# Where and how the last group's degree sums are formed, which banks its rounds go to, and how its stores are cut

## The chip, the cores and the metric

One core of a Trainium2 chip. The metric is the device time of one execution in microseconds, as the median of several runs; a profile of one execution is read beside it. TensorE (PE) multiplies, VectorE (DVE) and ScalarE (ACT) work elementwise, GpSimd (POOL) likewise, and SyncE (SP) issues the DMAs.

## The reference

`x` is 8192 x 128, `adj` is 8192 x 8192, both f32.

```
def _L0_gnn_ref(X, H):
    msg = jnp.matmul(H.T, X)
    inv_deg = 1.0 / H.sum(axis=0)
    inv_deg = jnp.where(jnp.isinf(inv_deg), 0.0, inv_deg)
    return msg * inv_deg[:, None]
h = jnp.maximum(_layernorm(x, axis=-1), 0.0)
x = x + _L0_gnn_ref(h, adj)
```

So each column of `adj` gives one row of the output: the weighted sum of the rows of `h`, divided by the column's own sum, its degree, and added to that row of `x`.

## The kernel before

The 8192 columns of `adj` are worked in four groups of 2048, that is 16 blocks of 128 columns. Within a group the 8192 rows are taken in 64 tiles of 128 rows: four tiles at the head, then ten iterations of six. A tile is a DMA of 1 MB into one of six buffers `adj_raw`; SyncE issues them all in order.

A group's blocks are of two kinds. Of the last three groups' 16 blocks, 12 are split: ScalarE rounds them to `adj_hi` (L351), VectorE subtracts to get `adj_lo` (L531), and TensorE makes three products for each of three banks (`multiply_split`, L720: nine products of 512 columns in a tile), into the banks 0 to 2, with `h` as the weights, so that the sums stand with the features along the partitions. The other four blocks are whole: TensorE multiplies them in f32 with `adj_raw` as the weights (`multiply_whole`, L696, two instructions for each), with a column of ones beside `h`, so that the degrees come out with the sums (banks 3 and 4). In a tile the whole blocks come first, then the nine split products.

The degrees of the split blocks are added up over the tiles elementwise: GpSimd adds the first four blocks in `deg_pool` (L274), VectorE the other eight in the banks 5 and 6 (L549). VectorE's last addition of a group (L546) puts the sums into `deg_dve` in SBUF. What is left is a sum over the 128 partitions. For the groups 0 to 2 it is done while the next group is under way: TensorE turns each block through the identity (`turn_degrees`, L751) into bank 7, one turn behind each of some products, and ScalarE copies it with an accumulator, which sums the row (L393). For the last group it is done in the last tile: behind each of the first six products `between_last` has TensorE multiply two degree blocks by a column of ones (`sum_degrees`, L763, two instructions for each block), into 12 columns of bank 7.

The split sums have to be turned too. A round is four blocks, one bank: ScalarE copies the bank to SBUF (`copy_split`, L381), TensorE turns its four blocks (`turn_block`, L778), and VectorE multiplies each block by the inverse degrees and adds `x` (`finish_block`, L573). In a group's last tile the nine products run bank by bank, so that bank 0 is final after three. In the last group, round 0 is turned after the sixth product, rounds 1 and 2 after the last.

At the end of the kernel VectorE does, in this order: wait for the whole sums, invert their degrees (L581, L564, L566, L568) and finish the four whole blocks; wait for the degree columns, invert them (L596 and the same three lines), and finish the rounds 0, 1 and 2. SyncE stores the four whole blocks (L250), then each round when it is finished (L255), 256 KB each, and waits for all stores.

Of the kernel before, what the change touches and what calls it, by code (L numbers as in the profile page):

```python
# [7 lines left out]
ALU = mybir.AluOpType  # L8
# [4 lines left out]
P = 128  # L13
# [16 lines left out]
def build_gnn_kernel(nc: bass.Bass, x: bass.AP, adj: bass.AP, out: bass.AP):  # L30
# [30 lines left out]
    def round_blocks(g, r):  # L61
        return range(r * PER_ROUND, min((r + 1) * PER_ROUND, SPLIT[g]))
# [14 lines left out]
    with ExitStack() as ctx:  # L77
        def sb(name, shape, dt=F32):
            return ctx.enter_context(nc.sbuf_tensor(name, shape, dt))

        def sem(name):
            return ctx.enter_context(nc.semaphore(name))
# [12 lines left out]
        split_sums = sb("split_sums", [P, MAX_COLS])  # L95
        whole_sums = sb("whole_sums", [P, WHOLE_BANKS, max(PER_BANK) * SUM_W])
        identity = sb("identity", [P, P])
        one = sb("one", [P, 1])
        stats = sb("stats", [P, RAW, 6])
        moments = sb("moments", [P, RAW, 2])  # L100
        var_eps = sb("var_eps", [P, RAW])
# [20 lines left out]
        pool_added = sem("pool_added")  # L122
        multiplied = sem("multiplied")
        whole_final = sem("whole_final")
        degrees_final = sem("degrees_final")
        degrees_read = sem("degrees_read")
        degrees_turned = sem("degrees_turned")
        split_final = sem("split_final")
# [1 line left out]
        split_copied = sem("split_copied")  # L130
        turned = sem("turned")
        round_finished = sem("round_finished")
        whole_finished = sem("whole_finished")
        constants_set = sem("constants_set")
        ones_set = sem("ones_set")
# [51 lines left out]
        def whole_bank_sums(g):  # L187
            return sums[:, WHOLE_BANK0:WHOLE_BANK0 + WHOLE_BANKS, 0:PER_BANK[g] * SUM_W]

        def degree_columns(g):  # L190
            return sums[:, TURN_BANK, 0:SPLIT[g]]

        def degree_sums(g):
            flat = sums[:, DEGREE_BANK0:DEGREE_BANK0 + 2, :].rearrange("p b c -> p (b c)")
            return flat[:, 0:split_cols(g) - pool_cols(g)]

        def turn_bank(g, r):

            return TURN_BANK if g < GROUPS - 1 else (DEGREE_BANK0, DEGREE_BANK0 + 1, SPLIT_BANK0)[r]

        @block.sync
        def _(sp):
            def load_adj(g, i, k):
                s = slot(g, i, k, RAW)
                sp.dma_start(adj_raw[:, s, :],  # L205
                             adj_tiles[:, tile_of(i, k), g * GROUP_COLS:(g + 1) * GROUP_COLS]
                             ).then_inc(adj_landed[s], 16)

            def reload(g, i, k0, k1):
                for k in range(k0, k1):  # L210

                    wait_back(sp, multiplied, g, i, k, RAW)
                    wait_back(sp, deg_added, g, i, k, RAW)
                    wait_back(sp, pool_added, g, i, k, RAW)
                    load_adj(g, i, k)

            def load_x(n):
                rows = slice(x_parts[n], x_parts[n + 1])
                sp.dma_start(x_sb[:, rows, :], x_tiles[:, rows, :]).then_inc(x_landed[n], 16)  # L219

            load_x(0)
            reload(0, None, 0, 1)
            load_x(1)
            reload(0, None, 1, 3)
            load_x(2)
            reload(0, None, 3, HEAD)
            reload(0, 0, 0, RAW // 2)
            load_x(3)
            reload(0, 0, RAW // 2, RAW)
            reload(0, 1, 0, RAW)  # L230
            for n, (i0, i1) in enumerate(x_stretches):
                load_x(4 + n)
                with sp.Fori(i0, i1) as i:
                    reload(0, i, 0, RAW)
            for g in range(1, GROUPS):
                reload(g, None, 0, HEAD)
                with sp.Fori(0, 4) as i:
                    reload(g, i, 0, RAW)

                sp.wait_ge(whole_finished, g)  # L240
                sp.wait_ge(round_finished, ROUNDS * g)
                sp.dma_start(out_tiles[:, (g - 1) * BLOCKS:g * BLOCKS, :],
                             x_sb[:, (g - 1) * BLOCKS:g * BLOCKS, :]).then_inc(stored, 16)
                with sp.Fori(4, ITERS) as i:
                    reload(g, i, 0, RAW)

            t0 = (GROUPS - 1) * BLOCKS
            sp.wait_ge(whole_finished, GROUPS)
            t1 = t0 + SPLIT[GROUPS - 1]
            sp.dma_start(out_tiles[:, t1:, :], x_sb[:, t1:, :]).then_inc(stored, 16)  # L250
            for r in range(ROUNDS):
                sp.wait_ge(round_finished, ROUNDS * (GROUPS - 1) + r + 1)
                blocks = round_blocks(GROUPS - 1, r)
                rows = slice(t0 + blocks.start, t0 + blocks.stop)
                sp.dma_start(out_tiles[:, rows, :], x_sb[:, rows, :]).then_inc(stored, 16)  # L255
            sp.wait_ge(stored, 16 * (GROUPS + ROUNDS))

        @block.gpsimd
        def _(pool):
# [26 lines left out]

            nc.gpsimd.memset(identity[:, :], 0.0).then_inc(constants_set, 1)
            nc.gpsimd.memset(minus_half[:, :], -0.5).then_inc(constants_set, 1)
            nc.gpsimd.memset(one[:, :], 1.0).then_inc(ones_set, 1)
            pool.wait_ge(constants_set, 2)  # L290
            nc.gpsimd.affine_select(out=identity[:, :], in_=identity[:, :], compare_op=ALU.not_equal,
                                    fill=1.0, base=0, pattern=[[-1, P]],
# [170 lines left out]
        def _(dve):  # L463
# [123 lines left out]

            def inverse_split(g):
                def reciprocals(to):
                    if g < GROUPS - 1:  # L590
                        dve.wait_ge(degrees_read, ROUNDS * (g + 1))
                        degrees = deg_sums[:, 0:SPLIT[g]]
                    else:
                        dve.wait_ge(degrees_final, 1)
                        degrees = degree_columns(g)
                    step(nc.vector.reciprocal(to, degrees.rearrange("p (b j) -> p b j", b=1)))  # L596

                inverse(reciprocals, 0, 1, SPLIT[g])

            def finish_round(g, r):  # L600
                dve.wait_ge(turned, ROUNDS * g + r + 1)
                for j, b in enumerate(round_blocks(g, r)):
                    last = finish_block(g, b, sums[:, turn_bank(g, r), j * P:(j + 1) * P])
                last.then_inc(round_finished, 1)

            def finish_during(g, t):
# [65 lines left out]
                iteration(g, ITERS - 1)  # L672

            g = GROUPS - 1
            dve.wait_ge(whole_final, GROUPS)
            finish_whole(g, whole_bank_sums(g))
            inverse_split(g)
            for r in range(ROUNDS):
                finish_round(g, r)

# [1 line left out]
        def _(pe):  # L682
# [57 lines left out]
            def turn_degrees(g, r, j):  # L740
                if j == 0 and r == 0:
                    pe.wait_ge(deg_added, (g + 1) * TILES)
                    pe.wait_ge(pool_added, (g + 1) * TILES)
                    if g > 0:

                        pe.wait_ge(round_finished, ROUNDS * g)
                if j == 0 and r > 0:

                    pe.wait_ge(degrees_read, ROUNDS * g + r)
                b = round_blocks(g, r)[j]  # L750
                mm = nc.tensor.transpose(sums[:, TURN_BANK, j * P:(j + 1) * P], degree_block(g, b),  # L751
                                         identity[:, :])
                if b == round_blocks(g, r)[-1]:
                    mm.then_inc(degrees_turned, 1)

            def sum_degrees(j):

                g = GROUPS - 1
                if j == 0:
                    pe.wait_ge(deg_added, (g + 1) * TILES)  # L760
                    pe.wait_ge(pool_added, (g + 1) * TILES)
                    pe.wait_ge(round_finished, ROUNDS * g)
                mm = nc.tensor.matmul(degree_columns(g)[:, j:j + 1], degree_block(g, j), one[:, :],  # L763
                                      start=True, stop=True, skip_group_check=True)
                if j == SPLIT[g] - 1:
                    mm.then_inc(degrees_final, 1)

            def turn_block(g, r, j):
                b = round_blocks(g, r)[j]
# [13 lines left out]
            def finish_between(g, t):  # L783
# [5 lines left out]
                        turn_block(g, (t - 10) // 4, j)  # L789
                return between  # L790

            def between_last(j):
                if 2 * j < SPLIT[GROUPS - 1]:
                    for d in range(2 * j, 2 * j + 2):
                        sum_degrees(d)
                if j == 5:
                    for d in range(PER_ROUND):
                        turn_block(GROUPS - 1, 0, d)

            pe.wait_ge(ones_set, 3)  # L800
            for _ in range(WARM_UP):
                mm = nc.tensor.matmul(sums[:, TURN_BANK, 0:P], identity[:, :], identity[:, :],
                                      start=True, stop=True, skip_group_check=True)
            for g in range(GROUPS):
                for k in range(HEAD):
                    multiply(g, None, k, first=(k == 0),
                             between=finish_between(g - 1, k) if g > 0 else nothing)
                i0 = 0
                if g > 0:
                    i0 = 3  # L810
                    for i in range(i0):
                        for k in range(RAW):
                            multiply(g, i, k, between=finish_between(g - 1, HEAD + RAW * i + k))
                with pe.Fori(i0, ITERS - 1) as i:
                    for k in range(RAW):
                        multiply(g, i, k)
                for k in range(RAW - 1):
                    multiply(g, ITERS - 1, k)
                multiply(g, ITERS - 1, RAW - 1, last=True,
                         between=between_last if g == GROUPS - 1 else nothing)  # L820

# [28 lines left out]
```

## Time and profile before

| what | us |
|---|---|
| median of 3 runs | 796.5 (796.42 to 798.26) |
| the profiled execution's own time | 797.73 |
| its span, from the first to the last instruction | 796.0 |
| TensorE busy in it | 784.9 |
| VectorE busy in it | 767.1 |
| mean granted TensorE clock | 1.00 |

A row of a timeline gives the start in us from the span's start, the length, the engine, the line and the operation, the tile written and the tiles read, and how many instructions were merged. Tiles are counted from 0 in a group; the last is tile 63. A release in brackets names what ended the engine's idle time just before.

### The profile page before, as it was taken

How to read it: one execution, taken by the hardware profiler on the slowest of the kernel's cores; microseconds unless marked ns; L12 is line 12 of the kernel's file. 1: busy time of each engine (PE TensorE's matmuls, PEld its weight loads, DVE VectorE, ACT ScalarE, POOL GpSimd, SP SyncE). 2: the span in 40 equal slices, each digit the busy share in tenths (PEclk: the TensorE clock that was granted, in tenths of full speed). 3: DMA queues.
4: the chain of work that ended last, by engine and by line, in shares of the span. 5: the costliest groups of instructions: out<-in, count | busy, mean ns of one | idle time of the engine just before them, and what ended most of it. 6: DMA issues, size and time to landing. Idle time of an engine off the chain costs nothing.

```text
span 796.0 us, 14973 instructions
## 1 busy us (share of the span) xinstructions
PE 784.9 (99%) x4756; PEld 693.1 (87%) x4756; DVE 767.1 (96%) x681; ACT 525.0 (66%) x859; POOL 578.5 (73%) x285
## 2 busy tenths in 40 slices
PE   8899999999999999999999999999999999999997
PEld 7799999999888888888888888888888888888886
DVE  6999999998999999999999999999999999999996
ACT  3998888876675655665576656655667655656652
POOL 3545454433476889999959669999996768999993
PEclk9999999999999999999999999999999999999999
DMA  9999999999999999999999999999999999999981
GB/s 339 403 402 361 368 349 336 352 343 333 350 346 350 340 374 360 370 354 368 357 345 341 338 332 402 364 373 354 351 360 334 345 335 359 392 370 354 361 314 53
DMA packets 51758, 277.23 MB, mean 348 GB/s; under 512 B 4304, under 2 KB 18384, under 8 KB 18960
## 3 DMA queue, kind: packets, MB, share of 16 engines
q1 hardware_dynamic: 51728, 276.84, 95.3%
q8 instruction: 17, 0.28, 0.1%
q14 instruction: 13, 0.11, 0.0%
HBM read 272.63 MB, written 4.19 MB: 348 GB/s over the span
## 4 chain that ended last, share of the span: by engine, by line
PE 89%; DVE 5%; issue 2%; DMA 2%; SPq 1%; ACT 0%; DVEq 0%; ACTq 0%
PE sums L720 59%; PE sums L696 30%; DVE sums L549 2%; DMA adj_raw<-in_adj_dram 2%; SPq L205 1%; DVE adj_lo L531 1%; DVE x_sb L573 1%; PE sums L751 0%; PE sums L778 0%; SPq L219 0%; ACT adj_hi L351 0%; PE sums L763 0%; DVE inv_finite L566 0%; ACT h_all L320 0%; DVE inv_deg L596 0%
## 5 line engine op out<-in xcount | busy, mean ns | idle before, releaser
L274 POOL TENSOR_TENSOR deg_pool<-deg_pool,adj_raw 128x512 f32<-128x512 f32 (+1 forms) x252 | 545.5, 2165 | 151.9 <-DMA adj_raw<-in_adj_dram 63.9
L351 ACT ACTIVATE adj_hi<-adj_raw 128x1536 fp32r<-128x1536 f32 (+1 forms) x256 | 366.9, 1433 | 252.2 <-PE sums L720 232.3
L531 DVE TENSOR_TENSOR adj_lo<-adj_raw,adj_hi 128x1536 fp32r<-128x1536 f32 (+1 forms) x256 | 441.4, 1724 | 12.7 <-ACT adj_hi L351 10.4
L720 PE MATMUL sums<-adj_hi,h_fixed 128*128 128x512 f32 (+1 forms) x1536 | 411.4, 401 | 0.7 <-ACT h_fixed L356 0.6
L696 PEld LDWEIGHTS sums<-h_all,adj_raw 128*128 128x128 f32 x2304 | 291.9, 191 | 23.2 <-issue 3.4
L720 PEld LDWEIGHTS sums<-adj_hi,h_fixed 128*128 128x128 f32 x1536 | 265.6, 189 | 43.4 <-ACT h_fixed L356 1.0
L696 PE MATMUL sums<-h_all,adj_raw 128*128 (+1 forms) x2304 | 298.6, 275 | 4.1 <-ACT adj_hi L351 4.0
L549 DVE TENSOR_TENSOR sums<-adj_raw,sums 128x1024 f32<-128x1024 f32 x248 | 302.2, 1218 | 0.0
L720 PE MATMUL sums<-adj_lo,h_fixed 128*128 128x512 f32 (+1 forms) x768 | 211.7, 382 | 0.2 <-DVE adj_lo L531 0.2
L720 PEld LDWEIGHTS sums<-adj_lo,h_fixed 128*128 128x128 f32 x768 | 139.9, 188 | 29.3 <-DVE adj_lo L531 0.6
L356 ACT ACTIVATE h_fixed<-h_all 128x256 fp32r (+1 forms) x256 | 101.8, 402 | 0.8 <-DVE h_all L521 0.8
L281 POOL TENSOR_TENSOR rstd<-var_eps,minus_half 128x6 f32<-128x6 f32 x10 | 15.8, 1583 | 41.2 <-DVE var_eps L515 37.7
L337 ACT ACTIVATE h_all<-x_sb,shift,rstd (+1 forms) x60 | 24.1, 480 | 0.0
L328 ACT ACTIVATE h_all<-x_sb,neg_mean (+1 forms) x48 | 18.5, 388 | 0.0
L320 ACT ACTIVATE h_all<-x_sb (+1 forms) x48 | 14.1, 296 | 0.0
L521 DVE TENSOR_TENSOR h_all<-h_all,h_rounded 128x768 f32 (+2 forms) x11 | 10.7, 971 | 3.4 <-ACT h_rounded L343 3.4
L573 DVE SCALAR_TENSOR_TENSOR x_sb<-sums,inv_used,x_sb 128x128 f32<-128x128 f32 x50 | 13.9, 341 | 0.1
L381 ACT ACTIVATE split_sums<-sums 128x512 f32<-128x512 f32 (+1 forms) x12 | 6.3, 580 | 9.0 <-PE sums L720 9.0
L778 PE MATMUL sums<-identity,split_sums 128*128 128x128 f32 x46 | 11.1, 273 | 0.3 <-ACT split_sums L381 0.3
L393 ACT ACTIVATE deg_seen<-sums 128x128 f32<-128x128 f32 x34 | 8.9, 276 | 3.3 <-PE sums L751 3.3
L284 POOL TENSOR_TENSOR shift<-neg_mean,rstd 128x6 f32<-128x6 f32 x10 | 10.2, 1023 | 0.8
L271 POOL COPY deg_pool<-adj_raw 128x512 f32<-128x512 f32 (+1 forms) x4 | 5.5, 1365 | 6.2 <-DVE deg_dve L546 3.8
(48 smaller groups left out, 118.8 us busy)
## 6 DMA issues: line engine op xcount, KB each, us to landing
adj_raw<-in_adj_dram SPq DMA_DIRECT2D x256, 1024.0 KB, 5.9
out_dram<-x_sb SPq DMA_DIRECT2D x3, 1024.0 KB, 8.6
x_sb<-in_x_dram SPq DMA_DIRECT2D x3, 768.0 KB, 13.6
out_dram<-x_sb SPq DMA_DIRECT2D x4, 256.0 KB, 2.3
x_sb<-in_x_dram SPq DMA_DIRECT2D x1, 384.0 KB, 7.8
x_sb<-in_x_dram SPq DMA_DIRECT2D x1, 256.0 KB, 2.8
x_sb<-in_x_dram SPq DMA_DIRECT2D x1, 0.5 KB, 9.5
```

The lines of the kernel that those rows point to most:

```text
L274: nc.gpsimd.tensor_tensor(part, part, adj_cols, ALU.add).then_inc(pool_added, 1)
L281: nc.gpsimd.tensor_tensor(rstd[:, :], var_eps[:, :], minus_half[:, :], ALU.pow).then_inc(rstd_ready, 1)
L320: last = nc.scalar.activation(h_all[:, t0 + k, 0:D], x_sb[:, t0 + k, :], ACT.Copy, accum_out=row_sum[:, k:k + 1])
L328: last = nc.scalar.activation(h_all[:, t0 + k, 0:D], x_sb[:, t0 + k, :], ACT.Square, bias=neg_mean[:, k:k + 1], accum_out=square_sum[:, k: ...
L337: last = nc.scalar.activation(h_all[:, t0 + k, 0:D], x_sb[:, t0 + k, :], ACT.Relu, bias=shift[:, k:k + 1], scale=rstd[:, k:k + 1])
L351: nc.scalar.activation(adj_hi[:, s, 0:split_cols(g)], adj_raw[:, slot(g, i, k, RAW), 0:split_cols(g)], ACT.Copy).then_inc(hi_ready, 1)
L356: nc.scalar.activation(h_fixed[:, slot(g, i, k, RING), :, :], h_parts[:, tile_of(i, k), :, 0:D], ACT.Copy).then_inc(fixed_ready, 1)
L531: nc.vector.tensor_tensor(adj_lo[:, s, 0:cols], adj_raw[:, raw, 0:cols], adj_hi[:, s, 0:cols].bitcast(F32), ALU.subtract).then_inc(lo_read ...
L549: nc.vector.tensor_tensor(part, adj_cols, part, ALU.add).then_inc(deg_added, 1)
L573: return nc.vector.scalar_tensor_tensor(out=x_sb[:, rows, :], in0=total, scalar=inv_used[:, b:b + 1], in1=x_sb[:, rows, :], op0=ALU.mult, ...
L696: mm = nc.tensor.matmul(sums[:, WHOLE_BANK0 + j // PER_BANK[g], w:w + SUM_W], adj_raw[:, raw, c:c + P], h_all[:, t, 0:SUM_W], start=first ...
L720: mm = nc.tensor.matmul(sums[:, SPLIT_BANK0 + b, 0:w], weights, moving[:, s, c:c + w], start=first and p == 0, stop=last and p == 2, skip_ ...
```

## The change

The degree blocks of the last group are turned like those of the other groups, in its last but one tile (tile 62): behind the fourth, fifth and sixth product of that tile's split products stand four turns each, into the banks 7, 5 and 6. A first turn waits for VectorE's and GpSimd's last addition of the group, those of tile 63. VectorE, not ScalarE, sums each bank's four turned blocks with one reduction (128 x 512 to 128 x 4), inverts the degrees, and then finishes the whole blocks. The degree products of the last tile, the column `one` and its memset go. The last rounds are turned into the split sums' own banks 0, 1 and 2 instead of 5, 6 and 0. Each round is stored in two halves of two blocks, 128 KB, the first when its two blocks are finished.

```
-            return TURN_BANK if g < GROUPS - 1 else (DEGREE_BANK0, DEGREE_BANK0 + 1, SPLIT_BANK0)[r]
+            return TURN_BANK if g < GROUPS - 1 else SPLIT_BANK0 + r
+        def degree_bank(g, r):
+            return TURN_BANK if g < GROUPS - 1 else (TURN_BANK, DEGREE_BANK0, DEGREE_BANK0 + 1)[r]
...
             for r in range(ROUNDS):
-                sp.wait_ge(round_finished, ROUNDS * (GROUPS - 1) + r + 1)
                 blocks = round_blocks(GROUPS - 1, r)
-                rows = slice(t0 + blocks.start, t0 + blocks.stop)
-                sp.dma_start(out_tiles[:, rows, :], x_sb[:, rows, :]).then_inc(stored, 16)
-            sp.wait_ge(stored, 16 * (GROUPS + ROUNDS))
+                for j in range(0, len(blocks), 2):
+                    if j + 2 < len(blocks):
+                        sp.wait_ge(half_finished, r + 1)
+                    else:
+                        sp.wait_ge(round_finished, ROUNDS * (GROUPS - 1) + r + 1)
+                    rows = slice(t0 + blocks[j], t0 + blocks[j] + 2)
+                    sp.dma_start(out_tiles[:, rows, :], x_sb[:, rows, :]).then_inc(stored, 16)
+            sp.wait_ge(stored, 16 * (GROUPS + 2 * ROUNDS))
...
-            nc.gpsimd.memset(one[:, :], 1.0).then_inc(ones_set, 1)
...
                     last = finish_block(g, b, sums[:, turn_bank(g, r), j * P:(j + 1) * P])
+                    if g == GROUPS - 1 and j == 1:
+                        last.then_inc(half_finished, 1)
                 last.then_inc(round_finished, 1)
...
             g = GROUPS - 1
+            for r in range(ROUNDS):
+                dve.wait_ge(degrees_turned, ROUNDS * g + r + 1)
+                blocks = round_blocks(g, r)
+                turned_degrees = sums[:, degree_bank(g, r), 0:len(blocks) * P]
+                nc.vector.tensor_reduce(deg_sums[:, blocks.start:blocks.stop],
+                                        turned_degrees.rearrange("p (j c) -> p j c", c=P),
+                                        mybir.AxisListType.X, ALU.add).then_inc(degrees_read, 1)
+            inverse_split(g)
             dve.wait_ge(whole_final, GROUPS)
             finish_whole(g, whole_bank_sums(g))
-            inverse_split(g)
             for r in range(ROUNDS):
                 finish_round(g, r)
...
-            def sum_degrees(j):
-                g = GROUPS - 1
-                if j == 0:
-                    pe.wait_ge(deg_added, (g + 1) * TILES)
-                    pe.wait_ge(pool_added, (g + 1) * TILES)
-                    pe.wait_ge(round_finished, ROUNDS * g)
-                mm = nc.tensor.matmul(degree_columns(g)[:, j:j + 1], degree_block(g, j), one[:, :],
-                                      start=True, stop=True, skip_group_check=True)
...
+            def between_last_but_one(j):
+                if 3 <= j < 3 + ROUNDS:
+                    for d in range(len(round_blocks(GROUPS - 1, j - 3))):
+                        turn_degrees(GROUPS - 1, j - 3, d)
+
             def between_last(j):
-                if 2 * j < SPLIT[GROUPS - 1]:
-                    for d in range(2 * j, 2 * j + 2):
-                        sum_degrees(d)
                 if j == 5:
                     for d in range(PER_ROUND):
                         turn_block(GROUPS - 1, 0, d)
...
-                    multiply(g, ITERS - 1, k)
+                    multiply(g, ITERS - 1, k,
+                             between=between_last_but_one if g == GROUPS - 1 and k == RAW - 2 else nothing)
```

For the groups 0 to 2 `turn_degrees` keeps its waits on `degrees_read` between rounds; the last group's turns, which go to three banks, have none.

## Rows read from the trace of the kernel before

**Rows 1.** The page's busy times: busy us, share of the span, instructions.

```profile
PE 784.9 (99%) x4756; PEld 693.1 (87%) x4756; DVE 767.1 (96%) x681; ACT 525.0 (66%) x859; POOL 578.5 (73%) x285
```

**Rows 2.** The chain that ended last, 784 us on: start us, us, what.

```profile
785.15 0.23 PE sums L720
785.38 0.34 PE sums L763 x4
785.72 0.34 PE sums L720
...
788.77 0.35 PE sums L763 x4
789.15 0.24 DVE inv_deg L596
...
792.19 1.03 DVE x_sb L573 x4
```

**Rows 3.** TensorE's timeline, tiles 62 and 63 and the turns behind them.

```profile
781.96 1.62 PE L720 MATMUL sums<-adj_hi,h_fixed 128*128 128x512 f32 x6
...
784.09 1.05 PE L696 MATMUL sums<-h_all,adj_raw 128*128 128x129 f32 x8
784.90 0.48 PE L720 MATMUL sums<-adj_hi,h_fixed 128*128 128x512 f32 x1
...
786.25 0.48 PE L720 MATMUL sums<-adj_lo,h_fixed 128*128 128x512 f32 x1
...
788.29 0.47 PE L720 MATMUL sums<-adj_lo,h_fixed 128*128 128x512 f32 x1
...
789.36 0.70 PE L720 MATMUL sums<-adj_hi,h_fixed 128*128 128x512 f32 x2
789.90 0.40 PE L720 MATMUL sums<-adj_lo,h_fixed 128*128 128x512 f32 x1
790.14 0.60 PE L778 MATMUL sums<-identity,split_sums 128*128 128x128 f32 x4
790.99 0.66 PE L778 MATMUL sums<-identity,split_sums 128*128 128x128 f32 x4 [0.25 <-ACT split_sums L381]
```

**Rows 4.** VectorE's timeline, 774 us on.

```profile
781.59 1.22 DVE L546 TENSOR_TENSOR deg_dve<-adj_raw,sums 128x1024 f32<-128x1024 f32 x1
785.18 0.18 DVE L581 RECIPROCAL inv_deg<-sums 128x4 f32<-128x4 f32 x1 [2.38 <-PE sums L696]
...
786.00 1.13 DVE L573 SCALAR_TENSOR_TENSOR x_sb<-sums,inv_used,x_sb 128x128 f32<-128x128 f32 x4
789.15 0.23 DVE L596 RECIPROCAL inv_deg<-sums 128x12 f32<-128x12 f32 x1 [2.02 <-PE sums L763]
...
790.03 3.19 DVE L573 SCALAR_TENSOR_TENSOR x_sb<-sums,inv_used,x_sb 128x128 f32<-128x128 f32 x12
```

**Rows 5.** TensorE's timeline, a tile with four turns of group 0.

```profile
215.78 0.48 PE L720 MATMUL sums<-adj_hi,h_fixed 128*128 128x512 f32 x1
...
218.40 0.83 PE L696 MATMUL sums<-h_all,adj_raw 128*128 128x129 f32 x6
```

**Rows 6.** GpSimd's timeline, 760 us on.

```profile
759.37 23.45 POOL L274 TENSOR_TENSOR deg_pool<-deg_pool,adj_raw 128x512 f32<-128x512 f32 x8
```

**Rows 7.** ScalarE's timeline, 786.5 us on.

```profile
786.83 0.60 ACT L381 ACTIVATE split_sums<-sums 128x512 f32<-128x512 f32 x1 [6.64 <-PE sums L720]
...
790.34 0.60 ACT L381 ACTIVATE split_sums<-sums 128x512 f32<-128x512 f32 x1 [0.93 <-PE sums L720]
```

**Rows 8.** VectorE: a group of the page, busy us and mean ns; its timeline at the start.

```profile
L549 DVE TENSOR_TENSOR sums<-adj_raw,sums 128x1024 f32<-128x1024 f32 x248 | 302.2, 1218 | 0.0
...
3.57 0.88 DVE L467 BATCH_NORM_STATS2 stats<-x_sb 128x6 f32<-128x128 f32 x4 [2.57 <-DMA x_sb<-in_x_dram]
```

**Rows 9.** The rounds' stores, L255: issue time in ns, and time to landing.

```profile
L255 SPq DMA_DIRECT2D out_dram<-x_sb x3: 372/372/394, 791.2 to 793.3; - x3
...
DMA to landing us min/median/max: 2.3/2.4/2.4
```

**Rows 10.** Busy time of the engines in a stretch; at the end PEclk, DMA share, GB/s.

```profile
792.00:795.50 3.50, 0.00 (x0) 0.00 (x0) 1.22 (x5) 0.00 (x0) 0.00 (x0) 1.00 0.79 225
```

More of the change, by code:

```diff
@@ L97, in build_gnn_kernel @@
         identity = sb("identity", [P, P])
-        one = sb("one", [P, 1])
         stats = sb("stats", [P, RAW, 6])
@@ L124, in build_gnn_kernel @@
         whole_final = sem("whole_final")
-        degrees_final = sem("degrees_final")
         degrees_read = sem("degrees_read")
@@ L132, in build_gnn_kernel @@
         round_finished = sem("round_finished")
+        half_finished = sem("half_finished")
         whole_finished = sem("whole_finished")
@@ L188, in whole_bank_sums @@
             return sums[:, WHOLE_BANK0:WHOLE_BANK0 + WHOLE_BANKS, 0:PER_BANK[g] * SUM_W]
-        def degree_columns(g):
-            return sums[:, TURN_BANK, 0:SPLIT[g]]
         def degree_sums(g):
@@ L589, in reciprocals @@
                 def reciprocals(to):
[L590 to L596, printed above, removed]
+                    dve.wait_ge(degrees_read, ROUNDS * (g + 1))
+                    step(nc.vector.reciprocal(to, deg_sums[:, 0:SPLIT[g]].rearrange("p (b j) -> p b j",
+                                                                                    b=1)))
                 inverse(reciprocals, 0, 1, SPLIT[g])
@@ L746, in turn_degrees @@
                         pe.wait_ge(round_finished, ROUNDS * g)
-                if j == 0 and r > 0:
+                if j == 0 and r > 0 and g < GROUPS - 1:
                     pe.wait_ge(degrees_read, ROUNDS * g + r)
                 b = round_blocks(g, r)[j]
-                mm = nc.tensor.transpose(sums[:, TURN_BANK, j * P:(j + 1) * P], degree_block(g, b),
+                mm = nc.tensor.transpose(sums[:, degree_bank(g, r), j * P:(j + 1) * P], degree_block(g, b),
                                          identity[:, :])
@@ L754, in turn_degrees @@
                     mm.then_inc(degrees_turned, 1)
-            def sum_degrees(j):
-                g = GROUPS - 1
-                if j == 0:
-                    pe.wait_ge(deg_added, (g + 1) * TILES)
-                    pe.wait_ge(pool_added, (g + 1) * TILES)
-                    pe.wait_ge(round_finished, ROUNDS * g)
-                mm = nc.tensor.matmul(degree_columns(g)[:, j:j + 1], degree_block(g, j), one[:, :],
-                                      start=True, stop=True, skip_group_check=True)
-                if j == SPLIT[g] - 1:
-                    mm.then_inc(degrees_final, 1)
             def turn_block(g, r, j):
@@ L798, in between_last @@
                         turn_block(GROUPS - 1, 0, d)
-            pe.wait_ge(ones_set, 3)
+            pe.wait_ge(ones_set, 2)
             for _ in range(WARM_UP):
```

## Prediction

> **What bounds the kernel now.** I read the page first, for its busy shares. TensorE is busy for 784.9 of 796.0 us [rows 1], so through the body nothing but TensorE's own order of work counts, and the body is the same before and after. What can move lies in the last tiles, where the engines hand over one by one, so I read the chain of waits from 784 us on next. It runs along TensorE through the last tile, in turn 0.34 us for a product and 0.34 us for the two degree columns of L763 behind it, until 789.12 us; there it passes to VectorE, which inverts the degrees and then runs its finishing blocks without a gap that matters to 793.22 us [rows 2]. The reader should see that the rounds' sums are not what the rounds wait for: VectorE waits for the degrees.
>
> Third, the timelines. TensorE's [rows 3] shows a product beginning every 0.23 us in a plain tile but every 0.68 us (0.34 and 0.34 in [rows 2]) while two degree columns stand behind each: the last tile's nine products, which start at 784.90 us, have their last at 789.90. VectorE's [rows 4] shows it free from 782.81 us (781.59 and 1.22) to 785.18, and again from 787.13 to 789.15. The first hole is where the change puts its new work.
>
> **What goes.** Twelve degree columns in the last tile, six pairs, at 0.68 - 0.23 = 0.45 us each: 2.7 us of TensorE time between the last tile's start and its last product. The memset of one column at the start falls on GpSimd, long before the first tile; nothing.
>
> **What comes on TensorE.** Twelve turns in the last but one tile (tile 62). Such turns stand in the trace for group 0, one behind each of four products: that tile's products reach from 215.78 to 218.40, 2.62 us [rows 5], against 2.13 us (781.96 to 784.09) for a plain tile [rows 3]. That is 0.49/4 = 0.12 us a turn. Four in a bunch behind a degree pair in the last tile: 788.29 to 789.90 is 1.61 us for three products' pitch of 0.69, one pair at 0.45, and so 0.47 for four turns, the same 0.12. Twelve cost 1.41 us. Ends: nothing hidden is 0.12 each; 0.10 each would be 0.2 us less.
>
> The turns also bring a wait: the fourth product of tile 62 begins near 781.96 + 0.31 + 0.46 = 782.73 us, so the first turn is due near 783.05, and it waits for VectorE's and GpSimd's last addition of the group. These end at 782.81 [rows 4] and 759.37 + 23.45 = 782.82 us [rows 6]. The slack is 0.2 us, so I cost the wait at nothing. Behind it on TensorE would stand everything left of the kernel, so each microsecond by which GpSimd came later than this would go straight into the end.
>
> With 1.41 us more, the last tile's whole-column products end so that VectorE's work at 785.18 becomes possible at 786.59, and its split products start at 784.90 + 1.41 = 786.31. They then run at the plain pitch: third product at 786.85, sixth at 787.54. ScalarE's copy of round 0 began 0.58 us after the third product's start and takes 0.60 us (786.25, 786.83) [rows 3, 7], and the turn follows 0.05 us behind a copy (790.94 and 790.99): turns of round 0 from 788.00 us, where TensorE could have had them at 787.86. So 0.14 us is lost waiting for ScalarE, a cover that the degree products gave before. The four turns are done 0.60 to 0.66 us after their start [rows 3]: 788.65. The seventh product starts at 788.39, the ninth at 788.93 (0.54 for the two steps as from 789.36 to 789.90); round 1 turned by 789.77; ScalarE copies round 2 from 789.37 (0.44 after the ninth, as 789.90 to 790.34) to 789.97, and round 2 is turned by 790.68.
>
> **What comes on VectorE.** Three reductions, each 128 x 512 elements out of PSUM. The trace has no reduction. Bounds: an addition with a PSUM operand takes 1218 ns for 1024 columns, half of it 0.61 us; four statistics over 128 columns take 0.88 us in all [rows 8], which is the dearest nearby way to read 512 columns down to a few values. I take 0.61, since one instruction, not four, sets up the read. Turned degrees arrive at about 783.68, 784.38 and 785.08 us (0.70 apart: four turns and a product), so the reductions end near 785.7, and the inverse, 790.03 - 789.15 = 0.88 us [rows 4], near 786.58. Finishing the whole columns can begin at 786.59: the two meet, and the inverse has left the path. At 0.88 a reduction the inverse would end at 787.34, 0.75 us late. The Trainium skill speaks against this edit: "VectorE: DVE Perf Modes", Rules for kernel authors, calls a reduction on the hot path the slowest VectorE operation and says to restructure, and its errata section gives a PSUM read 120 cycles plus one per element at 0.96 GHz. By that a reduction would be 0.66 us, an estimate, and the end some 0.15 us later than by the row.
>
> Whole columns: 787.13 - 785.18 = 1.95 us [rows 4], to 788.54. Round 0 is there at 788.68. Twelve blocks take 3.19 us as before; round 1 makes them wait 0.08. VectorE ends at 791.93 instead of 793.22: **1.29 us earlier**. Ends: 791.73 (no waits at all), and with turns at 0.10 another 0.2 earlier, so 1.7; 792.48 with the dear reduction, so 0.74.
>
> **The stores.** The last store now carries 128 KB. It was 2.4 us from issue to landing [rows 9], and the three last stores kept the DMA engines busy 0.79 x 3.5 / 3 = 0.92 us each [rows 10]. Half the bytes save 0.46 us if the transfer shrinks with them, nothing if it is all fixed. I take 0.46, because the share of the DMA engines is near full for the whole 0.92 us, as bytes are. SyncE issues six instead of three at 0.37 us [rows 9], against a pair of blocks every 0.53 us (3.19/6): it keeps up. "DMA: Bandwidth & Descriptors", Anatomy of one DMA, in the Trainium skill holds that some 2 us of a small transfer are fixed, most of it the write's receipt, and the rest bytes at 436 GB/s (its fit is for transfers issued from GpSimd): that would give back only 0.30 us, an estimate, and an end 0.16 us later than by the row.
>
> **Sum.** 1.29 + 0.46 = 1.75 us off the span of 796.0: 794.25. The profiled execution took 797.73 us, 1.2 above the median of the runs, 796.5; taking the same 1.75 from the median gives 794.75, so 794.8. About 0.3% (2.4 us) is what a measurement of this kernel can tell from no change, and I expect to stay inside it.
>
> **Rivals.**
> 1. The reductions take over the path (0.88 us each). For it: VectorE and TensorE meet within 0.01 us in my sum, so any excess goes into the end. Against: one long instruction has been cheaper by the column than four short ones. Gain 0.74 + 0.46 = 1.2: 795.3.
> 2. The small stores save nothing at the end: gain 1.29, 795.2. Both together: 0.74, 795.8.
> 3. The other side: each two-block store occupies the DMA engines as long as a four-block one, 0.92 us. Stores then queue: the first pair is ready at 788.68 + 0.53 = 789.2, and with 2.4 - 0.92 = 1.5 us around the transfers the last lands at 789.2 + 1.5 + 6 x 0.92 = 796.2, where it landed at 793.25 + 2.4 = 795.65: 0.55 us slower, 797.05. It decides from 0.83 us a store upward. Against it: the engines are busy nearly in full during a store.
> 4. GpSimd's spans are rough. If its last addition ended 2.4 us later than shown, tile 62 would wait 2.2 us and eat more than the gain; it needs over 4.3 us to be slower by 0.3%. Against: its eight last additions stand close behind one another at the tiles' pace.
> 5. All terms at their good ends: 1.7 + 0.46 = 2.15, 794.35; only with the spread of the runs does that pass 0.3%.
>
> **Chances.** My sum 0.57; rivals 1 and 2 together 0.24; rival 3 0.04; rival 4 0.03 (about 0.02 of it past 0.3%); rival 5 0.12. The runs before differ by up to 1.8 us among themselves, so half of rival 5 and a tenth of my sum may be measured past 0.3%: faster 0.12. Slower by over 0.3%: 0.03, from rivals 3 and 4. Within: 0.85. The range reaches from rival 5 (794.35) less half a microsecond of spread to rivals 1 and 2 together (795.8) with 0.8 of spread: 793.9 to 796.6. The likeliest case's own range is 794.3 to 795.2.
>
> **What would show it.** In the profile after: no gap ahead of the first turns in tile 62, and that tile's nine products 1.4 us longer than a plain tile; the last tile's split products some 2.7 us shorter; reductions near 0.6 us, ended before the whole columns' sums are final; no idle time of VectorE between the whole columns and the last block over 0.2 us; its last block near 791.9 us; the last store landing under 2 us after issue. I am wrong if the first turn stands waiting for an addition, if the finishing of the whole columns begins well after TensorE released it, or if the stores queue.

## The result and the profile after

The changed kernel takes 795.39 us in the median of nine executions, the kernel before 797.47 beside it: a ratio of 0.9977, interval 0.9967 to 0.9986, so 1.8 us (1.1 to 2.6) less: a gain, but inside the 0.3% that I called no change. One execution of the nine, at a mean clock of 0.655, is left out of the ratio and of the counts below. The profiled execution has a span of 793.4 us and took 795.22.

The two spans differ by 2.6 us, but 1.2 of that is no work of the change (e3 below): the body reaches tile 62's split products at 780.76 instead of 781.96 [rows 3]. To compare the ends I count from that product's start. The tail is the time from there to the end of the span, 14.0 us before and 12.7 after (793.4 - 780.76); "last block" is the end of VectorE's last row counted from there, 11.26 before (793.22 - 781.96) and 9.97 after.

TensorE's timeline of the changed kernel, tiles 62 and 63 and the turns, to be read against [rows 3]:

```profile
780.76 1.17 PE L729 MATMUL sums<-adj_hi,h_fixed 128*128 128x512 f32 x4
781.77 0.60 PE L760 MATMUL sums<-identity,deg_pool 128*128 128x128 f32 x4
782.13 0.48 PE L729 MATMUL sums<-adj_hi,h_fixed 128*128 128x512 f32 x1
782.44 0.60 PE L760 MATMUL sums<-identity,deg_dve 128*128 128x128 f32 x4
...
784.25 1.06 PE L705 MATMUL sums<-h_all,adj_raw 128*128 128x129 f32 x8
785.06 0.71 PE L729 MATMUL sums<-adj_hi,h_fixed 128*128 128x512 f32 x2
...
786.75 0.66 PE L775 MATMUL sums<-identity,split_sums 128*128 128x128 f32 x4
787.16 0.71 PE L729 MATMUL sums<-adj_hi,h_fixed 128*128 128x512 f32 x2
787.70 0.39 PE L729 MATMUL sums<-adj_lo,h_fixed 128*128 128x512 f32 x1
...
788.78 0.66 PE L775 MATMUL sums<-identity,split_sums 128*128 128x128 f32 x4 [0.25 <-ACT split_sums L384]
```

Tile 62's nine products now reach from 780.76 to 784.25, 3.49 us against 2.13; the last tile's from 785.06 to the ninth at 787.70, 2.64 us against 5.00. VectorE's timeline, against [rows 4]:

```profile
780.40 1.22 DVE L549 TENSOR_TENSOR deg_dve<-adj_raw,sums 128x1024 f32<-128x1024 f32 x1
782.41 2.03 DVE L681 TENSOR_REDUCE deg_sums<-sums 128x4 f32<-128x512 f32 x3 [0.79 <-PE sums L760]
784.47 0.23 DVE L594 RECIPROCAL inv_deg<-deg_sums 128x12 f32<-128x12 f32 x1
...
785.15 0.17 DVE L571 TENSOR_TENSOR inv_used<-inv_clamped,inv_finite 128x12 f32<-128x12 f32 x1
785.41 0.18 DVE L584 RECIPROCAL inv_deg<-sums 128x4 f32<-128x4 f32 x1
785.82 0.17 DVE L567 TENSOR_SCALAR inv_clamped<-inv_deg 128x4 f32<-128x4 f32 x1 [0.23 <-DVE inv_deg L584]
...
786.42 4.31 DVE L576 SCALAR_TENSOR_TENSOR x_sb<-sums,inv_used,x_sb 128x128 f32<-128x128 f32 x16
```

The reader should see one unbroken row of sixteen finishing blocks where [rows 4] has four, a hole of 2 us, and twelve. The holes that are left are one of 0.79 us ahead of the reductions and one of 0.23 within an inverse. The three reductions, which that timeline shows as one row, by themselves (duration in ns, first and last start):

```profile
L681 DVE TENSOR_REDUCE deg_sums<-sums x3: 691/691/692, 782.4 to 783.7; 128x4 f32<-128x512 f32 x3
```

The halved stores of the changed kernel, L259, against [rows 9] (issue time in ns, first and last start, time to landing):

```profile
L259 SPq DMA_DIRECT2D out_dram<-x_sb x6: 388/418/452, 788.1 to 790.8; - x6
...
DMA to landing us min/median/max: 1.9/2.1/2.3
```

The engines' windows of the changed kernel over the stores (at the end PEclk, DMA share, GB/s), against [rows 10]:

```profile
788.90:792.20 3.30, 0.54 (x4) 0.30 (x4) 1.83 (x8) 0.00 (x0) 0.00 (x0) 1.00 0.99 285
```

SyncE's last instructions by their source line (duration in ns, first and last start), in the changed kernel:

```profile
L77 SPq COMPARE_BRANCH  x1: 38/38/38, 792.7 to 792.7; - x1
L77 SPq DRAIN  x1: 93/93/93, 793.1 to 793.1; - x1
```

And in the kernel before:

```profile
L77 SPq COMPARE_BRANCH  x1: 38/38/38, 795.6 to 795.6; - x1
L77 SPq DRAIN  x1: 7/7/7, 795.7 to 795.7; - x1
```

The seven stores now follow one another without a break (share 0.99 where [rows 10] has 0.79). The last landing frees SyncE's branch 1.9 us after the last issue (790.8 and 792.7) instead of 2.3 (793.3 and 795.6), but the drain behind the branch comes 0.4 us later instead of 0.1.

### The profile page after: what moved, and what is told of

Same layout as the page of the kernel before. It is cut to its first block, busy times and chain, and to the rows that moved or that the text cites. A ratio compares the mean times of both kernels' runs of the same rounds, so it can differ in the third digit from the quotient of the medians.

```text
span 793.4 us, 14954 instructions
## 1 busy us (share of the span) xinstructions
PE 784.8 (99%) x4744; PEld 693.0 (87%) x4744; DVE 771.7 (97%) x684; ACT 524.8 (66%) x859; POOL 575.0 (72%) x284
## 4 chain that ended last, share of the span: by engine, by line
PE 89%; DVE 3%; DMA 3%; issue 2%; ACT 1%; SPq 0%; ACTq 0%; DVEq 0%
PE sums L729 59%; PE sums L705 29%; DMA adj_raw<-in_adj_dram 3%; DVE sums L552 2%; DVE adj_lo L534 1%; DVE x_sb L576 1%; PE sums L760 1%; ACT adj_hi L354 0%; PE sums L775 0%; ACT h_all L331 0%; ACT h_all L340 0%; SPq L205 0%; ACT h_fixed L359 0%; SPq L219 0%; ACT h_all L323 0%
## 5 line engine op out<-in xcount | busy, mean ns | idle before, releaser
L323 ACT ACTIVATE h_all<-x_sb (+1 forms) x48 | 14.1, 295 | 0.0
```

What stands on the lines that cost most here:

```text
L323: last = nc.scalar.activation(h_all[:, t0 + k, 0:D], x_sb[:, t0 + k, :], ACT.Copy, accum_out=row_sum[:, k:k + 1])
```

## The experiments

The experiments were timed in three series (e1 to e4; e5 to e8; e9 to e11), each beside the kernel before; that gave 92 executions of it. Tails are from one profile each, to 0.1 us. The last column counts the executions whose mean granted TensorE clock is 0.997 or under.

| kernel | tail, last block us | median (lowest) us | ratio, interval | executions at a mean clock of 0.997 or under |
|---|---|---|---|---|
| before | 14.0, 11.26 | 796.96 to 797.59 by series (796.36) | | 29 of 92 |
| changed | 12.7, 9.97 | 795.39 (795.05) | 0.9977 (0.9967 to 0.9986) | 0 of 8 |
| e1 turns only | 12.7, 9.97 | 795.40 (795.02) | 0.9976 (0.9966 to 0.9986) | 0 of 11 |
| e2 stores only | 15.1, 12.47 | 797.85 (796.33) | 1.0002 (0.9992 to 1.0012) | 4 of 11 |
| e3 one kept | 12.7, 9.97 | 795.45 (795.27) | 0.9978 (0.9968 to 0.9987) | 0 of 10 |
| e4 inverse last | 13.2, 10.50 | 795.85 (795.75) | 0.9985 (0.9976 to 0.9994) | 0 of 11 |
| e5 last round halved | 12.6, 9.97 | 795.67 (795.25) | 0.9978 (0.9969 to 0.9987) | 1 of 11 |
| e6 turns early | 13.1, 10.42 | 795.85 (795.50) | 0.9986 (0.9977 to 0.9995) | 0 of 11 |
| e7 reduced twice | 13.3, 10.48 | 795.98 (795.67) | 0.9989 (0.9979 to 0.9999) | 0 of 11 |
| e8 wide columns | 14.1, 11.32 | 797.23 (796.61) | 1.0002 (0.9992 to 1.0012) | 0 of 11 |
| e9 two rounds halved | 12.6, 9.97 | 795.23 (794.85) | 0.9979 (0.9970 to 0.9988) | 0 of 11 |
| e10 columns back | 15.0, 12.33 | 797.72 (797.36) | 1.0018 (1.0009 to 1.0027) | 3 of 11 |
| e11 banks before | 12.7, 9.97 | 795.33 (794.96) | 0.9979 (0.9970 to 0.9988) | 0 of 11 |

**e1, the turns without the stores.** On the changed kernel:

```
-                for j in range(0, len(blocks), 2):
...
+                sp.wait_ge(round_finished, ROUNDS * (GROUPS - 1) + r + 1)
+                sp.dma_start(out_tiles[:, rows, :], x_sb[:, rows, :]).then_inc(stored, 16)
```

> The changed kernel, but the last rounds are stored whole, 256 KB each, as before. The tail is counted from the start of tile 62's split products to the end of the span: 14.0 us before, 12.65 after. Theory A (the degrees' new way gives 1.3 us at VectorE's last block, and the halved last store gives back almost nothing, because SyncE leaves its program later): VectorE's last block ends 9.97 us after the start of tile 62's split products as after, the last landing takes 2.35 us, SyncE's last branch is followed by its drain within 0.1 us, the tail is 12.75, and the time is within 0.2 us of the changed kernel's. Theory B (the halved stores give the 0.46 us of the prediction): tail 13.1, time 0.46 above the changed kernel's.

Theory A: tail and time are the changed kernel's. The whole measurable gain is the degrees'; the halved stores add nothing that can be measured.

**e2, the stores without the turns.** The reverse of e1, on the kernel before:

```
+                    if g == GROUPS - 1 and j == 1:
+                        last.then_inc(half_finished, 1)
...
+                for j in range(0, len(blocks), 2):
```

> The kernel before, with only the stores of the last rounds cut in halves of 128 KB. Theory A: VectorE's last block ends 11.26 us after the start of tile 62's split products as before; the last landing takes 1.9 us instead of 2.35, SyncE's drain follows its last branch 0.3 us later than before, and the tail is 13.85 to 13.95 instead of 14.0: no difference that can be measured. Theory B: tail 13.55, time 0.46 us under the kernel before.

No difference, as Theory A had it (1.0002); the executions at a mean clock above 0.997 have a median of 796.70 (7 of them), those of the kernel before in the same series 796.71 (20). But the profile does not have the tail that either theory gave: VectorE's last block came 1.21 us late. Windows of e2's profile (busy us of each engine, then PEclk, DMA share, GB/s):

```profile
783.80:787.90 4.10, 4.10 (x33) 3.84 (x32) 1.80 (x8) 0.75 (x2) 0.00 (x0) 1.00 0.21 60
787.90:791.30 3.40, 3.40 (x15) 2.77 (x15) 1.97 (x9) 1.04 (x2) 0.00 (x0) 0.50 0.17 48
```

VectorE's timeline of e2, its finishing of the rounds:

```profile
789.14 1.13 DVE L578 SCALAR_TENSOR_TENSOR x_sb<-sums,inv_used,x_sb 128x128 f32<-128x128 f32 x4 [0.17 <-PE sums L785]
791.21 2.16 DVE L578 SCALAR_TENSOR_TENSOR x_sb<-sums,inv_used,x_sb 128x128 f32<-128x128 f32 x8 [0.94 <-PE sums L785]
```

In this one profile, from 787.9 to 791.3 us, TensorE was granted a clock of 0.50, the lower of its two levels (1.2 instead of 2.4 GHz), right behind the 4.1 us in which the one-column products of L770 alternate with the split products. Its turns then came late, and VectorE waited 1.1 us for them. That is a cause that I had not thought of, and the columns on the clock in the table follow it up: in the kernel before, the 29 executions with a mean clock of 0.997 or under have a median of 798.08 us, the other 63 of 796.78. (An execution can also lose clock after TensorE's last row, where there is nothing left for it to slow down: in the changed kernel's profile the granted clock is 0.68 from 792.4 us on, behind TensorE's last row.)

**e3, the memset kept.** On the changed kernel:

```
+        one = sb("one", [P, 1])
...
+            nc.gpsimd.memset(one[:, :], 1.0).then_inc(ones_set, 1)
...
-            pe.wait_ge(ones_set, 2)
+            pe.wait_ge(ones_set, 3)
```

> The changed kernel, with the one-column tile and its memset at the start kept, which nothing reads, and TensorE's warm-up waiting for it. The body of the changed kernel's profile reached tile 62's split products at 780.76 us, that of before at 781.96. Theory A (that 1.2 us is the arrival of the first loads, which differs from run to run): time as the changed kernel's within 0.5 us, with any start of the first ScalarE rounding between 6.7 and 8.3 us. Theory C (the memset that went makes the start earlier and steadier): tile 62 at 782 again, and the time 1.2 us above the changed kernel's with runs that differ by over 2 us.

Theory A: 795.45 us, as the changed kernel, and with the memset its profile reaches tile 62's split products at 781.00, not 782. So the 1.2 us by which the two profiles differ ahead of tile 62 are no work of the memset. They are there where group 1 begins, at 210.81 us against 212.01, and e5's profile, also of a kernel with the change, reached tile 62 at 781.82.

**e4, the inverse behind the whole columns.** On the changed kernel:

```
-            inverse_split(g)
             dve.wait_ge(whole_final, GROUPS)
             finish_whole(g, whole_bank_sums(g))
+            inverse_split(g)
```

> The changed kernel, but VectorE inverts the split degrees after it has finished the whole columns, as before. Theory A (VectorE sets the end from the whole columns on, and the inverse's 0.88 us lie hidden ahead of them): VectorE's last block ends 0.8 to 0.9 us later, and so does the kernel. Theory D (TensorE's turns of the rounds set the end): the inverse falls into a wait for the turns, and the last block comes at most 0.3 us later.

Between the two: the last block 0.53 us later, the lowest time 0.7. VectorE's timeline of e4:

```profile
785.48 0.18 DVE L584 RECIPROCAL inv_deg<-sums 128x4 f32<-128x4 f32 x1 [0.91 <-PE sums L705]
...
786.29 1.13 DVE L576 SCALAR_TENSOR_TENSOR x_sb<-sums,inv_used,x_sb 128x128 f32<-128x128 f32 x4
787.33 0.22 DVE L594 RECIPROCAL inv_deg<-deg_sums 128x12 f32<-128x12 f32 x1
...
788.21 3.19 DVE L576 SCALAR_TENSOR_TENSOR x_sb<-sums,inv_used,x_sb 128x128 f32<-128x128 f32 x12
```

The inverse stands in VectorE's row here (787.33 to 788.21), and no wait for the turns follows, so Theory A's mechanism stands. Blocks and inverse take 5.11 us (786.29 to 791.40) against 4.31 for the sixteen blocks alone, 0.80 more. But the whole columns begin 0.07 us sooner (4.58 us after the start of tile 62's split products at 780.90, against 4.65), and their inverse takes 0.81 us instead of 1.01, since the hole of 0.23 is gone: 0.80 - 0.07 - 0.20 = 0.53.

**e5, only the last round halved.** On the changed kernel:

```
+                step = 2 if r == ROUNDS - 1 else len(blocks)
-                for j in range(0, len(blocks), 2):
+                for j in range(0, len(blocks), step):
...
```

> The changed kernel, but only the last round is stored in halves: four stores at the end instead of six, and a SyncE program shorter by two stores. Theory A (the six small stores lengthen SyncE's program, and its drain comes 0.4 us after its last branch instead of 0.1): last landing 1.9 us as with six, drain within 0.1 us of the branch, tail from tile 62's split products 12.3 us instead of 12.67, and the lowest time 0.35 us under the changed kernel's. Rival (the late drain comes with any landing of a small store): drain 0.4 us behind the branch, tail 12.67, no difference.

Half of Theory A held: the drain is back within 0.2 us of the branch, in the trace of e5:

```profile
L77 SPq COMPARE_BRANCH  x1: 38/38/38, 794.0 to 794.0; - x1
L77 SPq DRAIN  x1: 7/7/7, 794.2 to 794.2; - x1
```

The other half fell: no small store lands in under 2.2 us now, behind the 256 KB of round 1. What the drain gives, the landing takes.

**e9, rounds 1 and 2 halved.** As e5, with `step = 2 if r > 0 else len(blocks)`.

> The changed kernel, with round 0 stored whole and rounds 1 and 2 in halves: five stores at the end, one fewer than in the changed kernel, one more than with the last round alone halved. There the drain followed the branch at once, but the last landing took 2.2 us instead of 1.9, behind a store of 256 KB. Theory A (a place in SyncE's program that six stores pass and four do not gives the late drain; the last landing is short when no 256 KB store is just ahead): last landing 1.9 to 2.0 us; the drain either 0.1 us behind the branch, then the tail is 12.3 us from tile 62's split products and this is the shortest of all, or 0.4, then it is 12.67. Rival (stores of any cut end when the DMA engines have moved the last megabyte): tail 12.5 to 12.7 in either case.

The last store lands 2.0 us after its issue, the drain comes 0.2 us behind the branch (792.8 and 793.0), and then SyncE waits 0.4 us at the end where the changed kernel waits 0.2. The tail is 12.6, as the rival has it. This kernel has the lowest time of all, 794.85 us, 0.2 under the changed kernel's, and the intervals of the two overlap nearly whole: no version was found that is measurably better.

**e6, the degree turns two products earlier.** On the changed kernel:

```
-                if 3 <= j < 3 + ROUNDS:
-                    for d in range(len(round_blocks(GROUPS - 1, j - 3))):
+                if 1 <= j < 1 + ROUNDS:
+                    for d in range(len(round_blocks(GROUPS - 1, j - 1))):
```

> The changed kernel, with the degree turns two products earlier in tile 62, behind its second, third and fourth product. Theory A (the first turn waits for VectorE's last addition, which ends just where the turn now stands): the first turn begins where it does now, 1.0 us after the split products' start, two products come after it, and everything behind is 0.4 to 0.46 us later. By the prediction's slack of 0.2 us it would be 0.26 us later. Rival (the additions end earlier than the profile says, and the wait is empty): no difference.

Theory A: the first turn in the trace of e6 stands 0.96 us after the split products' start at 780.80, now behind a wait; in the changed kernel it is 1.01 us (780.76 to 781.77). The last block is 0.45 us later:

```profile
781.76 0.63 PE L760 MATMUL sums<-identity,deg_pool 128*128 128x128 f32 x4 [0.25 <-DVE deg_dve L549]
```

So the slack is 0.05 us (1.01 - 0.96) and not the 0.2 that I forecast: the turn begins 0.10 us behind the additions' end (781.66), a handover that I had left out. The profile names VectorE's addition as what the turn waits for; GpSimd's ends within 0.01 us of it in the changed kernel (781.63 and 781.62), so the two are not told apart.

**e7, one reduction more.** On the changed kernel:

```
+                if r == ROUNDS - 1:
+                    nc.vector.tensor_reduce(deg_seen[:, 0, 0:len(blocks)],
+                                            turned_degrees.rearrange("p (j c) -> p j c", c=P),
+                                            mybir.AxisListType.X, ALU.add)
```

> The changed kernel, with a fourth reduction, of the last turned bank into a tile that nothing reads, ahead of the third. A reduction took 0.69 us. Theory A (the inverse ends 0.03 us before the whole sums are final, so the reductions have no cover left): VectorE's last block and the end come 0.6 to 0.7 us later. Rival (VectorE waits for the turned rounds later on, which hides a late inverse): under 0.3 us later.

The last block is 0.51 us later and the lowest time 0.6: nearer to Theory A, so VectorE has next to no cover left ahead of the whole columns. The hole of 0.23 us has moved: in the trace of e7 it stands one instruction earlier, as 0.28 us ahead of the reciprocal.

```profile
786.26 0.18 DVE L584 RECIPROCAL inv_deg<-sums 128x4 f32<-128x4 f32 x1 [0.28 <-DVE inv_used L571]
```

One instruction more ahead of it, and it sits one instruction earlier in the order: that fits a place in VectorE's program better than a cost of the operation. In e6, where VectorE waits 0.55 us just ahead of the whole columns' inverse, the hole keeps its place and its 0.23 us. What it is, no run shows.

**e8, the kernel before with wide degree columns.**

```
-        one = sb("one", [P, 1])
+        one = sb("one", [P, 64])
...
-                mm = nc.tensor.matmul(degree_columns(g)[:, j:j + 1], degree_block(g, j), one[:, :],
+                mm = nc.tensor.matmul(sums[:, TURN_BANK, j:j + 64], degree_block(g, j), one[:, :],
```

> The kernel before, with the degree column of ones 64 columns wide: each degree product writes 64 columns, the next one the same but one further, so that column j still ends with the degree of block j. Of 32 executions of the kernel before, the 12 with a mean granted clock of 0.997 or under have a median of 798.2 us, the other 20 of 796.7; no execution of the changed kernel and of its three variants was under 0.998. Theory E (the clock falls in the last tile because twelve degree products of one column leave TensorE little to do there): with 64 columns nearly no execution is under 0.998 and the times lie within 0.6 us of one another but for a few, 796.5 to 797.2, with the tail at full clock as before or up to 0.5 us longer. Rival (the clock falls at that place whatever the products' width, by the wait for ScalarE's copies or by chance): a third of the executions under 0.998 and times up to 799 as before.

The clock did as Theory E said, none of 11 under 0.998, against 9 of 33 executions of the kernel before in the same series. The times did as its rival said: the median is 797.23, and five of the eleven lie above 797.3, up to 799.29 at a mean clock of 1.00. So the clock is not the only source of the spread, and taking the low clock away has not made this kernel faster than the one before (1.0002).

**e10, the one-column products put back into the changed kernel.**

```
...
+                nc.tensor.matmul(sums[:, TURN_BANK, j:j + 1], degree_block(g, j), one[:, :],
+                                 start=True, stop=True, skip_group_check=True)
...
```

> The changed kernel, with the twelve one-column degree products of the kernel before put back behind the last tile's first six products; nothing reads what they give. TensorE's turns of round 0 come 2.5 to 2.7 us later and VectorE waits for them: tail 15.1 to 15.3 us instead of 12.67, time 797.5 to 798 at full clock. Theory E (these products let the clock fall): a quarter to a third of the executions with a mean granted clock of 0.997 or under, as in the kernel before (21 of 65), against 1 of 73 with the products gone. Rival (the clock falls by chip and chance): none or one of the executions.

Three of 11 executions have a clock of 0.997, against none of the 22 of e9 and e11 in the same series, and they are the three slowest, 799.00 to 800.14 us; the others, at 0.999 and above, have a median of 797.69. At full clock the last block is 2.36 us later (12.33 against 9.97), a little under the forecast: VectorE waits 2.25 us for the turns.

```profile
789.91 3.29 DVE L578 SCALAR_TENSOR_TENSOR x_sb<-sums,inv_used,x_sb 128x128 f32<-128x128 f32 x12 [2.25 <-PE sums L777]
```

**e11, the banks as before.** On the changed kernel:

```
-            return TURN_BANK if g < GROUPS - 1 else SPLIT_BANK0 + r
+            return TURN_BANK if g < GROUPS - 1 else (DEGREE_BANK0, DEGREE_BANK0 + 1, SPLIT_BANK0)[r]
...
-                    if g < GROUPS - 1 and r == 0:
+                    if r == 0:
```

> The changed kernel, with the last rounds turned into the banks 5, 6 and 0 as before instead of 0, 1 and 2, TensorE waiting ahead of the first for the three reductions, which ended 2.3 us earlier. Theory A (the banks only free the degree turns from a wait and cost nothing themselves): tail 12.67 and VectorE's last block 9.97 us after tile 62's split products, time within 0.2 us of the changed kernel's. Rival (turns into the banks just read by VectorE are slower): over 0.3 us later.

Theory A: no difference. The banks neither cost nor give anything.

Counted over all runs: kernels with one-column products in the last tile (before, e2, e10) have 36 of 114 executions at 0.997 or under, those with the products gone or wide 1 of 106. So the one-column products go with the lost clock; what about them lets it fall, no run shows.

## Why the prediction was right, and where not

**VectorE's last block: right to the hundredth, which is luck, since terms are wrong both ways.** Forecast 791.93 - 781.96 = 9.97 us after tile 62's split products, measured 9.97 in the changed kernel and five variants. The turns cost 1.36 us in tile 62 instead of 1.41, so the whole columns could begin at 4.59 us (785.35) against 4.63; they began at 4.65, behind the inverse. The reduction was mis-sized: 691 ns where I took 610 from the addition. The Trainium skill's "VectorE: DVE Perf Modes", errata section, gave an estimate of 0.66, nearer to the trace than my row. My wrong size did no harm: the first bunch of turns came 1.01 us after the split products' start instead of 1.09, and the bunches 0.67 us apart instead of 0.70, so the reductions ended at 3.68 us (784.44) against 3.74 (785.7). The inverse ended at 785.32, 0.03 us before the whole columns could begin. These then took 2.1 us instead of 1.95, by the hole of 0.23, and the 0.2 us that I had VectorE wait for the rounds (788.54 to 791.93, less 3.19) went into that hole. A slip of mine is in that wait: ScalarE's copy by my own rows ends at 786.85 + 0.58 + 0.60 = 788.03, so the turns of round 0 were due at 788.08 and not 788.00, and the forecast 0.08 us later. The last tile's products are 2.36 us shorter, as my timeline has them (5.00 to 2.62), not the 2.7 that I gave as a sign.

**The wait in tile 62: costed right at nothing, with the slack wrong.** I had 0.2 us; e6 shows 0.05, and there the turns two products earlier cost 0.45.

**The stores: the step that failed.** I forecast 0.46 us less at the end. The last store did land 0.4 us sooner after its issue (1.9 against 2.3), so the term itself was near. But from the last block to the end it is 2.67 us instead of 2.78, 0.1 less and not 0.46. What I left out, and so put at nothing, is SyncE's way out of its program. With six stores it took from branch to drain 0.4 to 0.5 us, in the changed kernel, e2, e3, e4, e6, e7, e10 and e11 alike; with three, four or five, 0.1 to 0.2 (before, e1, e8, e5, e9). That took back 0.3 of it. Where the drain was early, other waits took it: in e5 the landing of 2.2 us, in e9 the 0.4 us behind the drain. e1 and e2 each show that the stores' net worth is too small to measure. That the drain's delay is the program's length at a certain place is argued from that order only; the mechanism stays open. The Trainium skill's fixed two microseconds ("DMA: Bandwidth & Descriptors", Anatomy of one DMA) would have given 0.30 at the landing, an estimate; the trace has 0.4, between that and my 0.46.

**The sum.** In the profiles the tail is 1.3 us shorter instead of 1.75. The times differ by 1.8 (1.1 to 2.6). The 0.5 between is about what the clock would give, which I had taken as 1.00 throughout because the one profile of before shows it so: 29 of 92 executions of the kernel before are at 0.997 or under and 1.24 us slower in the mean (798.22 against 796.98), which is 0.4 us on an average execution, and the change removes these nearly all. Not by design: it takes away the work behind which the clock fell. Above 0.997 the times agree with the tail: the kernel before has medians of 796.71, 796.88 and 796.67 in the three series, and the variants with the changed kernel's last block (e1, e3; e5; e9, e11) lie 1.2 to 1.4 under them. That the clock alone makes the rest is still not shown, since e8 has no execution at low clock and no gain. So 794.8 is near the measured 795.39, and the ratio near the forecast, by luck in part: one term too many (0.4 of stores) and, if it is the clock, one missing (0.4) cancel. The 795.39 lies above the 794.3 to 795.2 that I gave the likeliest case, and nearest to rival 2's 795.2.

**The rivals.** Slow reductions: 0.69, no. (My 0.15 us for a reduction of 0.66 was too much as well: with the bunches 0.70 us apart, as I had them, only the last reduction's 0.05 would have counted.) Small stores that save nothing: this is what happened in effect, though by another way: SyncE's exit took the time back. Stores that queue: in part, and that was one of my signs of being wrong. They follow one another at a share of 0.99, but a half takes half the engines' time, 0.45 us (3.3 us at 285 GB/s are 7.2 halves), so the queue is short: they land 1.9 to 2.3 us after issue. Still, at that rate the 1.05 MB of the seven stores take 3.7 us, an estimate, so an earlier last block would have met engines that were still busy. GpSimd late: its last addition ends with VectorE's, at 781.63, and cost nothing.

## What to carry to other kernels

Work that sits between two engines' handovers can be moved one tile ahead if its inputs are final there; find the place by the end of the input, not by the slack that a merged row suggests. Count the end of the program as a stage: a shorter last transfer is worth only what the issuing engine's exit leaves of it. And look at the granted clock over many executions, not over one profile: here 36 of 114 executions with one-column products in the tail lost clock, and the one of them that was profiled ran at half clock for 3.4 us.

## What the runs showed of the hardware that was not expected

TensorE's rows were busy for 4.10 of 4.10 us before its clock fell to 0.50 in e2, with 512-column and one-column products in turn. The Trainium skill ("TensorE: Matmul & The Clock Gate", What's actually happening) says that TensorE's clock is throttled by default and that activity releases it. The trace agrees with its two levels (1.00 and 0.50), but here the clock fell though the rows had shown no pause. With the same products 64 columns wide and the same pitch (0.68 us, 784.47 to 785.15 in e8) no execution of 11 fell to 0.997.

A reduction of 128 x 512 elements out of PSUM took 691 to 692 ns in all three rows of the changed kernel, 1.35 ns for each element of a partition against 1.19 for the addition of [rows 8].
